# A decoder layer on one core: each score quad issued as two TensorE units, all engine orders changed, VectorE norms with a subtracted mean

## The edit

The unit `scores` of quad q becomes two units, `scores(q, 0)` and `scores(q, 1)`, each with a place of its own on TensorE. In 22 of the 64 quads the two places are not neighbours, so other units run between the halves; in the other 42 the halves follow each other as before. The matmuls and the waits of a half are the same. All places on all engines are given anew. In the layer norms that VectorE applies itself (the first block of the first row, the second and third block of the last row) the mean is subtracted straight from the `bn_aggr` result, and the instruction that writes its negative is left out; `mv` has two buffers for that.

```diff
 UNITS = [
-    ("cut", 0, ("fc",), dict(act=101, pool=22)),
+    ("cut", 0, ("fc",), dict(act=66, pool=14)),
...
 ATTENTION = [
-    dict(scores=14, weigh=21, max=(14, 15), exp=(13, 14, 15, 16), rsum=19, scale=4),
+    dict(scores=(14, 15), weigh=24, max=(13, 15), exp=(12, 13, 14, 15), rsum=18, scale=3),
...
-    dict(scores=90, weigh=101, max=(122, 124), exp=(138, 140, 141, 142), rsum=132, scale=35),
-    dict(scores=94, weigh=102, max=(127, 129), exp=(146, 147, 148, 149), rsum=135, scale=36, ot_hi=159, ot_lo=140),
+    dict(scores=(111, 114), weigh=126, max=(122, 125), exp=(137, 138, 142, 143), rsum=132, scale=36),
+    dict(scores=(116, 119), weigh=127, max=(126, 129), exp=(145, 146, 148, 149), rsum=135, scale=37, ot_hi=159, ot_lo=143),
...
-    dict(scores=121, weigh=136, max=(163, 165), exp=(185, 186, 187, 188), rsum=179, scale=49),
+    dict(scores=(145, 150), weigh=167, max=(162, 165), exp=(184, 186, 188, 190), rsum=178, scale=49),
...
-        out["pe"] += [(at["scores"], "scores", 0, (q,)), (at["weigh"], "weigh", 0, (q,))]
+        out["pe"] += [(at["scores"][i], "scores", 0, (q, i)) for i in range(2)]
+        out["pe"].append((at["weigh"], "weigh", 0, (q,)))
...
-            scored = args[0] + 1
+            scored = 2 * args[0] + args[1] + 1
         if name in BANKED:
-            ring = MISC_BANKS if 0 < scored < QUADS else MISC_BANKS + S_BANKS
+            ring = MISC_BANKS if 0 < scored < 2 * QUADS else MISC_BANKS + S_BANKS
...
+            own = on_vector(k, b)
             for t2 in range(2):
+                mean = mv[i][:, count % 2, t2, 0:1] if own else nmean[i][:, count % 2, t2:t2 + 1]
                 ins = eng.tensor_scalar(xn_at(k, b, half)[:, t2, :], x_sb[:, x_at(b, half) + t2, :],
-                                        nmean[i][:, count % 2, t2:t2 + 1], rstd[i][:, count % 2, t2:t2 + 1],
-                                        ALU.add, ALU.mult)
+                                        mean, rstd[i][:, count % 2, t2:t2 + 1],
+                                        ALU.subtract if own else ALU.add, ALU.mult)
...
-            def scores(_, q):
+            def scores(_, q, i):
                 n = q // 2
-                if q % 2 == 0:
+                if (q % 2, i) == (0, 0):
...
-                for i in range(2):
-                    if q:
-
-                        pe.wait_ge(exp_ready, 4 * (q - 1) + 2 * i + 2)
-                    m = 2 * (q % 2) + i
-                    for par in range(2):
...
+                if q:
+
+                    pe.wait_ge(exp_ready, 4 * (q - 1) + 2 * i + 2)
+                m = 2 * (q % 2) + i
+                for par in range(2):
...
-                    dve.tensor_scalar(nmean[i][:, count % 2, :], mv[i][:, :, 0], -1.0, None, ALU.mult)
-                    dve.tensor_scalar(veps[i][:, count % 2, :], mv[i][:, :, 1], EPS, None, ALU.add).then_inc(var_ready[i], 1)
+                    if not on_vector(k, b):
+                        dve.tensor_scalar(nmean[i][:, count % 2, :], moments[:, :, 0], -1.0, None, ALU.mult)
+                    dve.tensor_scalar(veps[i][:, count % 2, :], moments[:, :, 1], EPS, None, ALU.add).then_inc(var_ready[i], 1)
```

More of the change, by code:

```diff
@@ L37 @@
 UNITS = [
-    ("cut", 0, ("fc",), dict(act=101, pool=22)),
+    ("cut", 0, ("fc",), dict(act=66, pool=14)),
     ("cut", 0, ("first",), dict(act=3, dve=7)),
[L40 to L57, removed]
+    ("cut", 0, ("o",), dict(act=10, pool=2)),
+    ("cut", 0, ("qk",), dict(act=0, dve=4)),
+    ("cut", 0, ("v0",), dict(act=5, dve=9)),
+    ("cut", 0, ("v1",), dict(act=21, pool=5)),
+    ("fc", 0, (0,), dict(pe=131, dve=146)),
+    ("fc", 0, (1,), dict(pe=152, dve=169)),
+    ("feat", 0, (), dict(act=26, dve=25)),
+    ("first", 0, (0,), dict(pe=10, act=6, dve=11)),
+    ("first", 0, (1,), dict(pe=11, act=8, dve=12)),
+    ("fk", 0, (0,), dict(pe=161, act=194, pool=51)),
+    ("fk", 0, (1,), dict(pe=193, act=233, pool=65)),
+    ("fr", 0, (0,), dict(pe=163, act=198)),
+    ("fr", 0, (1,), dict(pe=202, act=246)),
+    ("fv", 0, (0,), dict(pe=171, dve=187, sp=37)),
+    ("fv", 0, (1,), dict(pe=215, dve=234, sp=41)),
+    ("kf", 0, (0,), dict(pe=39, act=50)),
+    ("kf", 0, (1,), dict(pe=48, act=71)),
+    ("kv", 0, (), dict(pe=70, dve=81)),
     ("ld", 0, (1,), dict(sp=4)),
     ("ld", 0, (2,), dict(sp=5)),
-    ("ld", 0, (3,), dict(sp=7)),
-    ("ld", 0, (4,), dict(sp=10)),
-    ("ld", 0, (5,), dict(sp=11)),
+    ("ld", 0, (3,), dict(sp=9)),
+    ("ld", 0, (4,), dict(sp=11)),
+    ("ld", 0, (5,), dict(sp=12)),
     ("ld", 0, (6,), dict(sp=14)),
-    ("ld", 0, (7,), dict(sp=15)),
+    ("ld", 0, (7,), dict(sp=16)),
     ("ln1", 0, (0,), dict(dve=0, do=2, pool=0)),
@@ L67 @@
     ("ln2", 0, (0,), dict(dve=95, pool=24)),
[L68 to L72, removed]
+    ("ln2", 0, (1,), dict(dve=102, pool=27)),
+    ("ln3", 0, (0,), dict(dve=153, pool=45)),
+    ("ln3", 0, (1,), dict(dve=182, pool=52)),
+    ("load", 0, ("fc",), dict(sp=13)),
+    ("load", 0, ("feat",), dict(sp=1)),
     ("load", 0, ("o",), dict(sp=0)),
-    ("load", 0, ("rest",), dict(sp=12)),
+    ("load", 0, ("rest",), dict(sp=8)),
@@ L109 @@
[L109 to L113, removed]
+    ("mix", 0, (0,), dict(dve=171, pool=48)),
+    ("mix", 0, (1,), dict(dve=192, pool=59)),
+    ("op", 0, (0, 0), dict(pe=55, dve=61)),
+    ("op", 0, (0, 1), dict(pe=58, dve=71)),
+    ("op", 0, (1, 0), dict(pe=88, dve=94)),
+    ("op", 0, (1, 1), dict(pe=92, dve=100)),
+    ("pt", 0, (0, 0), dict(pe=115, act=141)),
@@ new lines @@
+    ("pt", 0, (0, 1), dict(pe=117, act=144)),
+    ("pt", 0, (1, 0), dict(pe=120, act=147)),
+    ("pt", 0, (1, 1), dict(pe=122, act=151)),
+    ("pt", 0, (2, 0), dict(pe=137, act=167)),
+    ("pt", 0, (2, 1), dict(pe=140, act=172)),
+    ("pt", 0, (3, 0), dict(pe=146, act=177)),
+    ("pt", 0, (3, 1), dict(pe=147, act=178)),
+    ("pv", 0, (0,), dict(pe=125)),
+    ("pv", 0, (0, 0), dict(act=153, dve=138)),
+    ("pv", 0, (0, 1), dict(act=156, dve=139)),
+    ("pv", 0, (1,), dict(pe=149)),
+    ("pv", 0, (1, 0), dict(act=181, dve=164)),
@@ new lines @@
+    ("pv", 0, (1, 1), dict(act=183, dve=167)),
+    ("qk", 0, (0, 0), dict(pe=8, act=4, dve=8, sp=2)),
+    ("qk", 0, (0, 1), dict(pe=9, act=7, dve=10, sp=3)),
+    ("qk", 0, (1, 0), dict(pe=13, act=11, dve=14, sp=7)),
+    ("qk", 0, (1, 1), dict(pe=21, act=27, dve=27, sp=10)),
+    ("t1", 0, (0,), dict(pe=5, act=1, dve=5)),
+    ("t1", 0, (1,), dict(pe=6, act=2, dve=6)),
+    ("t2", 0, (0,), dict(pe=93, act=112, dve=101)),
+    ("t2", 0, (1,), dict(pe=105, act=123, dve=118)),
+    ("t3", 0, (0,), dict(pe=154, act=187)),
@@ L114 @@
+    ("t3", 0, (1,), dict(pe=173, act=209)),
+    ("v", 0, (0, 0), dict(pe=17, act=16)),
+    ("v", 0, (0, 1), dict(pe=16, dve=16)),
+    ("v", 0, (0, 2), dict(pe=12, act=9)),
+    ("v", 0, (0, 3), dict(pe=20, dve=20)),
+    ("v", 0, (1, 0), dict(pe=30, act=34)),
+    ("v", 0, (1, 1), dict(pe=28, dve=35)),
+    ("v", 0, (1, 2), dict(pe=29, act=33)),
+    ("v", 0, (1, 3), dict(pe=37, dve=38)),
     ("warm", 0, (-3, 1), dict(pe=1)),
@@ L119 @@
     ("warm", 0, (2, 2), dict(pe=7)),
[L120 to L127, removed]
+    ("warm", 0, (6, 1), dict(pe=376)),
+    ("warm", 0, (7, 1), dict(pe=381)),
+    ("warm", 0, (11, 1), dict(pe=392)),
+    ("warm", 0, (12, 1), dict(pe=378)),
@@ L133 @@
[L133 to L138, removed]
+    ("xn", 0, (2, 1), dict(dve=145, pool=40)),
+    ("xn", 0, (3, 0), dict(dve=152, pool=43)),
+    ("xn", 0, (3, 1), dict(dve=157, pool=44)),
+    ("xs", 0, (0,), dict(pe=99)),
+    ("xs", 0, (0, 0), dict(act=125, dve=108)),
+    ("xs", 0, (0, 1), dict(act=127, dve=109)),
@@ L155 @@
[L155 to L161, removed]
+    ("fc", 1, (0,), dict(pe=228, dve=253)),
+    ("fc", 1, (1,), dict(pe=243, dve=269)),
+    ("fk", 1, (0,), dict(pe=253, act=310, pool=89)),
+    ("fk", 1, (1,), dict(pe=287, act=348, pool=101)),
@@ L162 @@
+    ("fr", 1, (0,), dict(pe=273, act=333)),
+    ("fr", 1, (1,), dict(pe=297, act=361)),
+    ("fv", 1, (0,), dict(pe=280, dve=310, sp=50)),
+    ("fv", 1, (1,), dict(pe=312, dve=343, sp=56)),
+    ("kv", 1, (), dict(pe=159, dve=174)),
     ("ld", 1, (0,), dict(sp=18)),
@@ L210 @@
[L210 to L214, removed]
+    ("ln3", 1, (1,), dict(dve=289, pool=87)),
+    ("mix", 1, (0,), dict(dve=275, pool=82)),
+    ("mix", 1, (1,), dict(dve=303, pool=93)),
+    ("op", 1, (0, 0), dict(pe=132, dve=147)),
+    ("op", 1, (0, 1), dict(pe=138, dve=159)),
+    ("op", 1, (1, 0), dict(pe=179, dve=196)),
@@ new lines @@
+    ("op", 1, (1, 1), dict(pe=182, dve=200)),
+    ("pt", 1, (0, 0), dict(pe=209, act=257)),
+    ("pt", 1, (0, 1), dict(pe=214, act=261)),
+    ("pt", 1, (1, 0), dict(pe=216, act=264)),
+    ("pt", 1, (1, 1), dict(pe=218, act=265)),
+    ("pt", 1, (2, 0), dict(pe=227, act=274)),
+    ("pt", 1, (2, 1), dict(pe=230, act=280)),
+    ("pt", 1, (3, 0), dict(pe=235, act=284)),
+    ("pt", 1, (3, 1), dict(pe=236, act=285)),
+    ("pv", 1, (0,), dict(pe=220)),
+    ("pv", 1, (0, 0), dict(act=269, dve=241)),
@@ new lines @@
```

(209 more changed lines are left out.)

390 lines of the change are left out of this document (86 added, 304 removed).

## What the kernel has to compute

```python
q, k, v = einsum(n, query_proj), einsum(n, key_proj), einsum(n, value_proj)  # 16 heads, 16/16/64 wide
attn = softmax(einsum('bnkh,bmhk->bnhm', q, k) / 4, axis=1)      # over the queries n
x = x + einsum('bnhv,dhv->bnd', einsum('bnhm,bmhv->bnhv', attn, v), output_proj)
x = x + cross_attention(ctx, ctx, _layernorm(x))   # exp feature maps, 64 keys, 16 heads, then fc
x = x + r * (relu(xk @ W_k.T) ** 2 @ W_v.T)        # r = sigmoid(xr @ W_r.T); xr, xk mix x with the row before

def _layernorm(x, axis=-1, eps=1e-05):
    m = jnp.mean(x, axis=axis, keepdims=True)
    v = jnp.var(x, axis=axis, keepdims=True)
    return (x - m) / jnp.sqrt(v + eps)
```

## Baseline

| | before |
|---|---|
| median of 3 runs | 442.53 us (442.26 to 443.19) |
| profiled execution | 441.47 us, span 439.7 us, granted clock 0.999 |
| PE busy | 422.5 us (96%) |
| DVE busy | 367.2 us (84%) |
| ACT busy | 303.1 us (69%) |
| POOL busy | 154.2 us (35%) |
| chain that ended last | PE 77%, DVE 8%, ACT 7%, issue 6%, DMA 1%, POOL 1% |

### Profiler output for the unedited kernel

How to read it: one execution, slowest core, us unless ns; L and a number is a source line. 1 busy time by engine, 2 the same in 40 slices (tenths; PEclk the granted TensorE clock), 3 DMA queues, 4 the chain that set the end, 5 groups by cost and what they waited for, 6 DMA issues and landing times.

```text
span 439.7 us, 8227 instructions
## 1 busy us (share of the span) xinstructions
PE 422.5 (96%) x2732; PEld 272.7 (62%) x2732; DVE 367.2 (84%) x674; ACT 303.1 (69%) x766; POOL 154.2 (35%) x199
## 2 busy tenths in 40 slices
PE   6999899999999999999999999999999999989987
PEld 5745464567546765665655875566566765368775
DVE  5788787879998888778999988799899979659875
ACT  4677986786796775765797576765796766717732
POOL 2172202136143333409152430425740443227510
PEclk9999999999999999999999999999999999999999
DMA  8668123724220001762013001636012000000001
GB/s 280 232 213 265 59 69 126 237 98 145 57 89 2 1 1 49 243 230 75 6 48 119 2 2 48 193 112 196 29 49 96 2 1 1 1 0 26 1 26 48
DMA packets 22193, 38.23 MB, mean 87 GB/s; under 512 B 2824, under 2 KB 7176, under 8 KB 21896
## 3 DMA queue, kind: packets, MB, share of 16 engines
q1 hardware_dynamic: 22152, 37.71, 25.7%
HBM read 23.02 MB, written 14.68 MB: 86 GB/s over the span
## 4 chain that ended last, share of the span: by engine, by line
PE 77%; DVE 8%; ACT 7%; issue 6%; DMA 1%; POOL 1%; SPq 0%; POOLq 0%; ACTq 0%; DVEq 0%
PE av_bank L921 24%; PE m_bank L853 9%; PE s_pair L907 9%; PE m_bank L857 6%; ACT e_sb L1210 3%; PE m_bank L977 3%; PE m_bank L1070 3%; DVE nmax L1446 3%; PE m_bank L1082 2%; PE m_bank L1160 2%; PE m_bank L1135 2%; PE m_bank L995 2%; PE m_bank L1190 2%; PE m_bank L941 2%; PE m_bank L855 1%
## 5 line engine op out<-in xcount | busy, mean ns | idle before, releaser
L1210 ACT ACTIVATE e_sb<-s_pair,nmax 128x512 f32<-128x512 f32 x256 | 173.7, 691 | 60.6 <-DVE nmax L1446 58.8
L1446 DVE TENSOR_REDUCE nmax<-s_pair 128x2 f32<-128x1024 f32 x128 | 152.6, 1213 | 22.5 <-PE s_pair L907 21.4
L921 PE MATMUL av_bank<-e_sb,v_sb 128*64 128x512 f32 x512 | 119.0, 600 | 0.7 <-POOL v_sb L1747 0.7
L1747 POOL TENSOR_TENSOR v_sb<-v_sb,rsum 128x256 f32<-128x256 f32 x64 | 39.3, 616 | 141.2 <-DVE rsum L1454 136.5
L921 PEld LDWEIGHTS av_bank<-e_sb,v_sb 128*64 128x64 f32 x512 | 33.1, 136 | 61.6 <-issue 55.9
L907 PE MATMUL s_pair<-q_st,k_st 64*128 64x512 f32 x256 | 50.5, 457 | 3.3 <-ACT e_sb L1210 3.3
L1210 ACT ACTIVATION_READ_ACCUMULATOR e_sb<-s_pair,nmax 128x1 f32 x256 | 53.1, 207 | 0.0
L907 PEld LDWEIGHTS s_pair<-q_st,k_st 64*128 64x128 f32 x256 | 21.0, 184 | 36.7 <-ACT e_sb L1210 25.9
L1756 POOL TENSOR_TENSOR rstd<-veps,power 128x2 f32<-128x2 f32 x24 | 17.3, 719 | 57.9 <-DVE veps L1510 57.9
L853 PE MATMUL m_bank<-wo_hi,ot_hi 128*128 128x256 f32 x128 | 36.6, 292 | 0.0
L857 PE MATMUL m_bank<-wo_lo,ot_hi 128*128 128x256 f32 x128 | 35.0, 279 | 0.0
(11 more groups left out here) (197 smaller groups left out, 817.7 us busy)
## 6 DMA issues: line engine op xcount, KB each, us to landing
q_st<-q_parts SPq DMA_DIRECT2D x31, 256.0 KB, 4.1
k_st<-k_parts SPq DMA_DIRECT2D x31, 256.0 KB, 3.3
k_parts<-qkt_hi SPq DMA_DIRECT2D x7, 512.0 KB, 3.1
k_parts<-qkt_lo SPq DMA_DIRECT2D x7, 512.0 KB, 4.2
q_parts<-qkt_hi SPq DMA_DIRECT2D x8, 256.0 KB, 2.1
q_parts<-qkt_lo SPq DMA_DIRECT2D x8, 256.0 KB, 2.3
out<-x_sb SPq DMA_DIRECT2D x7, 256.0 KB, 2.8
x_sb<-in_x SPq DMA_DIRECT2D x3, 512.0 KB, 5.1
```

What stands on the lines that cost most here:

```text
L921: mm = pe.matmul(av_bank[n % AV_BANKS][64 * par:64 * par + 64, :], v_sb[:, m, 2 * p + par, :], e_sb[:, (4 * q + 2 * i + par) % E_RING, :], ...
L1210: act.activation(e_sb[:, g % E_RING, :], s_pair[k // 2][:, k % 2, :], ACT.Exp, bias=nmax[:, g % 8:g % 8 + 1], accum_out=esum[:, q % 4, k:k ...
L1446: dve.tensor_reduce(nmax[:, at:at + 2], s_pair[i][:, :, :], AX_X, ALU.max, negate=True)\
L1747: pool.tensor_tensor(v_sb[:, m:m + 2, 2 * p:2 * p + 2, :], v_sb[:, m:m + 2, 2 * p:2 * p + 2, :], rsum[:, q % 4, :].rearrange("p (m h) -> p ...
```

## Measured

The edit saved 0.55% of the run time.

| | before | after |
|---|---|---|
| median | 442.39 us (440.92 to 443.98, 8 executions) | 439.87 us (439.34 to 440.21, 8 executions) |
| profiled execution | 441.47 us, span 439.7 us | 440.06 us, span 438.3 us |
| PE busy, rest of the span | 422.5 us, 17.2 us | 424.6 us, 13.7 us |

The ratio is 0.9945 (95% interval 0.9927 to 0.9964), 2.5 us faster. Two things stand out: the two profiled spans differ by only 1.4 us, and the executions of before are spread over 3.1 us where those of after lie within 0.9 us. Both come from TensorE's clock, as the first experiment shows.

What follows compares the result with a forecast made beforehand. TensorE was taken to bound the kernel, busy 422.5 of 439.7 us. The terms summed as 442.5 - 5.5 (waits and gaps) + 4.4 (shape changes), about 441.4 us; 441.2 us was predicted, between 436.5 and 446.5.

Steps and rivals of the forecast that it cites:

- The waits: TensorE's waits at the scores and other gaps shrink: 3.5 us gained there, 2 us elsewhere by new orders and shorter norms.
- the 4.8 us of gaps between 300 and 400 us: TensorE's idle time between 300 and 400 us, taken as the late attention: 4.8 of 17.2 us of all gaps.
- The price of the split: Steps into and out of the 64-row array shape on TensorE: 0.2 us for each of 22 split quads, 4.4 us.
- The strongest way to the other side: Every split quad pays both steps, 22 x 0.4 or 8.8 us, gaps only move: about 446 us; chance of slower 0.37.

Runs made afterwards that it cites:

- the first experiment: The kernel before with the new orders of all engines up to about 30 us and the old ones from there on: 443.33 us, ratio 1.0015.

## Looking back

### Why the prediction was right, and where it was not

The forecast was 441.2 us, a little faster; 439.87 us was measured, a ratio of 0.9945 to before. The direction and the range were right. The forecast added up 5.5 us gained from waits and gaps and 4.4 us lost to more changes of the array's shape, a gain of 1.1 us from 442.5 to 441.4 us; why 441.2 us was then named is not said. The measured gain is 2.5 us.

**The main cause** lies in the orders from about 290 us on: with the old orders up to there and the new ones behind, the kernel took 439.95 us, as much as the whole change gives. It has two parts of about equal size.

1. **The granted clock no longer falls in the last stage: 1.1 to 1.2 us.** After self-attention TensorE waits in short gaps for a norm and a feature map. Of 23 executions of the kernel before, 17 had a mean granted clock below 0.999 of full speed and took 442.2 us or more; the 6 at 0.999 took 441.0 to 441.4 us. No profile caught a fall in the kernel before itself. One did in a kernel that has the new orders up to about 30 us only, and so the old last stage: behind these gaps, just before 400 us, the clock fell to its lower level (1.2 in place of 2.4 GHz), and matmuls came 0.21 us apart that come 0.11 us apart at full clock. The change moves two units of dummy matmuls, whose results nothing uses, into these gaps. That alone, done in the kernel before, kept the clock at 0.999 or 1.0 in 12 of 12 executions and gave 441.27 us, ratio 0.9977 (0.9962 to 0.9991). The Trainium skill, "TensorE: Matmul & The Clock Gate", section "HAM oscillation — how this bites in real kernels", tells of the same cost, a clock that falls in waits so that the next work runs slower; there long waits for transfers bring it about, here no single gap was as long as a microsecond.

2. **TensorE loses less in the late attention: 1.3 us.** It is the rest between 441.2 us, the kernel before at full clock, and 439.9 us. In the profiles 1.0 us of it lies between the scores of quads 50 and 59, which start 60.09 us apart before and 59.05 us apart with the new late orders. These orders need the split: with the five split quads of this stretch joined again, and the clock as high, the kernel took 441.97 us, 2.0 us more, and 0.8 us more than the kernel before at full clock. A joined second half waits for exponentials that are just being made, and holds up all that stands behind it on TensorE; with other units between the halves, the chain stays on TensorE.

**The step that was left out is the clock.** The prediction took its terms from one profiled execution with the clock at 0.999, and set their sum off against a median in which most executions had a lower one. The two numbers stood in the table: 441.47 us for the profiled execution, 442.53 us for the median. Against executions at full clock the sum was nearly right: 1.1 us forecast, 1.3 us measured (1.4 us between the profiled spans).

**That the sum came so near is in part luck.** Both of its terms were about 2 us too high, and the errors cancel: TensorE's idle time fell by 3.5 us and not 5.5, its busy time rose by 2.1 us and not 4.4. The exchange also did not pay where most of it took place. Ahead of 290 us, where 17 of the 22 split quads lie, about 2 us less idle time stand against about 2 us of longer matmuls, and the kernel with the old orders there is as fast. What is left comes from the five splits behind and their orders.

**The waits** were forecast to give back 5.5 us, of it 3.5 at the scores and 2 elsewhere. Measured: the span less TensorE's busy time fell from 17.2 to 13.7 us, by 3.5 us; TensorE's own waits at the scores fell from 3.3 to 1.2 us, by 2.1 us. The prediction also took the 4.8 us of gaps between 300 and 400 us for the late attention. 2.5 us of them lie behind it, between 384 and 400 us, where the clock is lost.

**The price of the split** was put at 0.2 us for each of 22, 4.4 us in all. That a step into the 64-row shape costs 0.2 us is confirmed: a half takes 0.43 us behind a unit of another shape and 0.23 us behind one that also uses 64 rows. The Trainium skill, "TensorEngine Tiling (Array Packing)", section "Key Properties", says that a change of the tiling mode drains TensorE; the trace agrees with these 0.2 us. The sum was too high: where the unit between the halves uses 64 rows, the two halves take 0.43 + 0.23 = 0.66 us, the same as a whole quad. The scores' busy time rose by 2.8 us (50.5 to 53.3), not 4.4.

**The strongest way to the other side**, 446 us because the gaps only move while every split pays 0.4 us, did not come. Its own sum was off: 442.5 and 8.8 us are 451 us, so the 446 us still counted the 5.5 us of gaps as gained. Ahead of 290 us the outcome was indeed no gain, but no loss either; the start, where TensorE's first projection begins 0.95 us earlier, is included in that. The new orders depend on their splits, though: with 21 of them joined the kernel took 469.94 us (the second halves moved forward, with single waits of up to 4.3 us) or 467.16 us (the first halves moved back).

**What stays open.** Whether an order made for whole quads could have the late 1.3 us wasn't tried; joined quads in an order made for halves are an unfair test of that. The six small VectorE instructions that the norms lose (674 to 668 in all) were not run by themselves. One place in the traces suggests that they are worth little: the last two groups of transposes that wait for the second block's norm start 3.50 us apart before, and 3.42 us apart in the kernel with the new orders up to about 30 us only, whose norms are the new ones.

### What to carry to other kernels

Compare the profiled execution's own time with the median, and look at the mean granted clock of every execution, before a sum is built on one profile: a spread of 3 us in the times can be a clock that falls in some executions and not in others. A unit that holds up its engine because its second part waits for another engine is a candidate for a cut, but not every cut pays: here 5 late ones were worth 2.0 us to their order, and 17 earlier ones with theirs nothing in sum. What is put between the parts costs least if it uses the array in the same shape. When a change lays out everything anew, a kernel with the old orders up to some time and the new ones behind it tells quickly in which stretch the gain lies.

### What the runs showed of the hardware

The clock fell without any long gap. In the kernel with the new orders up to about 30 us only, the gaps ahead of the fall were 0.43, 0.78, 0.23, 0.55 and 0.27 us; the row of 392 to 396 us has TensorE busy for 2.80 of 4.00 us at full clock, and the clock was lower in the next two rows (0.84 and 0.73). The profiled execution of before was no busier at the same work, and kept its clock. Its rows, begun as far ahead of the first transposes (2.12 us):

```profile
390.45:394.45 4.00, 2.64 (x24) 2.20 (x22) 3.06 (x14) 0.60 (x1) 1.96 (x2) 1.00 0.00 0
394.45:398.45 4.00, 2.88 (x40) 2.30 (x38) 3.74 (x7) 1.78 (x3) 3.15 (x3) 1.00 0.02 4
```

So much the same gaps bring the clock down in some executions and not in others, and a single profile doesn't tell that a place is at risk. What decides it in an execution is not shown.

With two dummy matmuls (0.60 and 0.70 us in the trace) in each of two of these gaps, TensorE was busy for 2.72 and 3.45 us in the same two rows, and the clock held in 12 of 12 executions, although the longest single gap was then 0.93 us.
